# Reordering a recommendation tower's tail and its stretch behind the lookups

## What was changed

- `WHOLE_TILES` is 1: the second tile's rows are gathered unit by unit as well, so that each of its Grams needs its own chunk. From chunk 8 (10 before) on ScalarE does all copies of turned chunks.
- The last looked-up vector is copied in two parts: samples 0 to 127 by VectorE, and the other 384 by ScalarE behind `copy_twice(0)`. Gram 0 waits for the first part only. `copy_twice(1)` stands behind Gram 4 (5 before).
- In `ORDER` turn 8 goes behind Gram 2, turn 9 behind Gram 4, the first dense part ahead of Gram 4, turn 17 behind Gram 12 and the dense part of the third tile.
- Gram 14 goes ahead of the last turn (19), layer 2 of the third tile behind Gram 15 and the dense part of the last tile, its layer 3 behind layer 2 of the last tile; these use `ps_g` and a second `h2`, and ScalarE copies that `y`. ScalarE itself copies turn 19 ahead of Gram 14.
- The fold of a tile's last Gram goes to the start of the next Gram's step on VectorE.

```diff
@@ -50,7 +50,8 @@
 FIRST_HOT = 1 + GATHERED
 WARM_UP = (6, 5)
 TILES = BATCH // P
-WHOLE_TILES = TILES // 2
+LAST = TILES - 1
+WHOLE_TILES = 1
 WIDE = GATHERED % 4
 STREAMED = GATHERED - WIDE
 FIRST_STREAMED = 1 + WIDE
@@ -76,7 +77,7 @@
 CHUNK_STARTS = (*range(0, FIRST_HOT, CHUNK), FIRST_HOT)
 CHUNKS = len(CHUNK_STARTS) - 1
 assert CHUNKS == 1 + UNITS
-ACT_FROM = 2 * CHUNKS
+ACT_FROM = 2 * CHUNKS - 2
 
 EARLY = HOT - 1
 H1, H2 = 512, 256
@@ -84,13 +85,13 @@
 L2_ORDER = (0, 2, 1, 3)
 L1_DVE, L1_ACT = (0, 2), (1, 3)
 
-ORDER = (("gram", 0), ("turn", 7), ("gram", 1), ("turn", 8), ("gram", 2), ("turn", 9), ("gram", 3),
-         ("gram", 4), ("dense", 0), ("pairs a", 0), ("turn", 10), ("gram", 5), ("pairs b", 0), ("turn", 11), ("gram", 6),
+ORDER = (("gram", 0), ("turn", 7), ("gram", 1), ("gram", 2), ("turn", 8), ("gram", 3), ("dense", 0),
+         ("gram", 4), ("turn", 9), ("pairs a", 0), ("turn", 10), ("gram", 5), ("pairs b", 0), ("turn", 11), ("gram", 6),
          ("layer 2", 0), ("turn", 12), ("gram", 7), ("layer 3", 0), ("gram", 8), ("dense", 1), ("pairs a", 1), ("turn", 13),
          ("gram", 9), ("pairs b", 1), ("turn", 14), ("gram", 10), ("layer 2", 1), ("turn", 15), ("turn", 16), ("gram", 11),
-         ("layer 3", 1), ("turn", 17), ("gram", 12), ("dense", 2), ("pairs a", 2), ("pairs b", 2), ("turn", 18),
-         ("gram", 13), ("layer 2", 2), ("turn", 19), ("gram", 14), ("layer 3", 2), ("gram", 15), ("dense", 3),
-         ("pairs", 3), ("layer 2", 3), ("layer 3", 3))
+         ("layer 3", 1), ("gram", 12), ("dense", 2), ("turn", 17), ("pairs a", 2), ("pairs b", 2), ("turn", 18),
+         ("gram", 13), ("gram", 14), ("turn", 19), ("gram", 15), ("dense", 3), ("layer 2", 2),
+         ("pairs", 3), ("layer 2", 3), ("layer 3", 2), ("layer 3", 3))
 
 
 def pair_row(i, j):
@@ -264,6 +266,10 @@
         def move_hot(copy, i):
 
             return copy(xt[:, :, FIRST_HOT + i], ps_m[:, i % 2, :])
+
+        def move_last_hot(copy, samples):
+
+            return copy(xt[:, samples, FIRST_HOT + HOT - 1], ps_m[:, (HOT - 1) % 2, samples])
 
         def move_gram(copy, n, quads):
 
@@ -292,10 +298,21 @@
 
             return t * N1 + (n + 1 if t == TILES - 1 else 2 + n % 2 * 2)
 
-        def l2_block(m):
-            return ps_m[:, m, 2 * P:3 * P]
-
-        l3_row = ps_m[0:1, 0, BANK - P:BANK]
+        def l2_block(t, m):
+
+            return ps_g[:, 0, m, 2 * P:3 * P] if t == LAST - 1 else ps_m[:, m, 2 * P:3 * P]
+
+        def l3_row(t):
+
+            return (ps_g if t == LAST - 1 else ps_m[:, None])[0:1, 0, 0, BANK - P:BANK]
+
+        def y_of(t):
+
+            return y[0:1, t * P:(t + 1) * P].rearrange("p (g q) -> p q g", q=GROUP)
+
+        def l3_of(t):
+
+            return l3_row(t).rearrange("p (q g) -> p q g", q=GROUP)
 
         block = ctx.enter_context(nc.Block())
 
@@ -341,7 +358,8 @@
             sp.dma_start(b2_sb[:], b2).then_inc(biases_landed, 16)
             for first in range(early.stop, P, SINGLY_STEP):
                 fetch_rows(first)
-            sp.wait_ge(y_dve, TILES)
+            sp.wait_ge(y_dve, TILES - 1)
+            sp.wait_ge(y_act, 1)
             sp.dma_start(out, y[:]).then_inc(y_stored, 16)
             sp.wait_ge(y_stored, 16)
 
@@ -418,7 +436,7 @@
 
                 for m in range(N2):
                     pe.wait_ge(h2_act, t * N2 + m + 1)
-                    last = pe.matmul(l3_row, w3_sb[:, m:m + 1], h2[:, m, :],
+                    last = pe.matmul(l3_row(t), w3_sb[:, m:m + 1], h2[:, t // LAST, m, :],
                                      start=(m == 0), stop=(m == N2 - 1))
                 last.then_inc(l3_done, 1)
 
@@ -456,8 +474,10 @@
                 if u == 0 and t % (TILES // 2) == 0:
                     pe.wait_ge(second_copies, 1 + t // (TILES // 2))
                 if n == 0:
-                    pe.wait_ge(hot_xt_act, (HOT + 1) // 2)
+                    pe.wait_ge(hot_xt_act, HOT // 2)
                     pe.wait_ge(hot_xt_dve, HOT // 2)
+                if n == UNITS:
+                    pe.wait_ge(hot_xt_act, HOT // 2 + 1)
                 if t >= WHOLE_TILES or u == 0:
                     needed = t * CHUNKS + (1 + u if t >= WHOLE_TILES else CHUNKS - 1)
                     pe.wait_ge(xt_dve, dve_to(needed))
@@ -477,9 +497,10 @@
                 if t == 0:
                     pe.wait_ge(w1d_landed, 16)
                     pe.wait_ge(dense_t_landed, 16)
+                    pe.wait_ge(hot_xt_act, HOT // 2 + 1)
                 else:
-                    pe.wait_ge(h2_act, t * N2)
-                    pe.wait_ge(y_dve, t)
+                    pe.wait_ge(h2_act, min(t, LAST - 1) * N2)
+                    pe.wait_ge(y_dve, min(t, LAST - 1))
                 for n in range(N1):
                     pe.matmul(l1_block(t, n), w1d_sb[:, n * P:(n + 1) * P], dense_sb[:, t * P:(t + 1) * P],
                               start=opens_bank(t, n), stop=False, skip_group_check=True)
@@ -503,12 +524,15 @@
 
                 if t == 0:
                     pe.wait_ge(w23_landed, 32)
+                if t == LAST - 1:
+                    pe.wait_ge(z_dve, TILES * UNITS - 1)
+                    pe.wait_ge(z_act, TILES * UNITS - 1)
                 pe.wait_ge(h1_dve, (t + 1) * 2)
                 for m in range(N2):
                     for n in L2_ORDER:
                         if m == 0 and n % 2:
                             pe.wait_ge(h1_act, t * 2 + n // 2 + 1)
-                        last = pe.matmul(l2_block(m), w2_sb[:, n, m * P:(m + 1) * P],
+                        last = pe.matmul(l2_block(t, m), w2_sb[:, n, m * P:(m + 1) * P],
                                          h1[:, n, :], start=(n == 0), stop=(n == L2_ORDER[-1]))
                     last.then_inc(l2_done, 1)
 
@@ -580,10 +604,9 @@
             def move_y(t):
 
                 dve.wait_ge(l3_done, t + 1)
-                dve.tensor_copy(y[0:1, t * P:(t + 1) * P].rearrange("p (g q) -> p q g", q=GROUP),
-                                l3_row.rearrange("p (q g) -> p q g", q=GROUP)).then_inc(y_dve, 1)
-
-            dve.memset(h2[:], 0.0).then_inc(h2_zeroed, 1)
+                dve.tensor_copy(y_of(t), l3_of(t)).then_inc(y_dve, 1)
+
+            dve.memset(h2[:, 0], 0.0).then_inc(h2_zeroed, 1)
             dve.memset(hot_ids_r[:].bitcast(F32), 0.0).then_inc(hot_ids_zeroed, 1)
             dve.wait_ge(ident_ready, 1)
             dve.tensor_copy(select[:], ident[:, 0:HOT, None].broadcast_to([P, HOT, HOT_P])).then_inc(select_ready, 1)
@@ -607,19 +630,18 @@
                     dve.wait_ge(looked_up, i)
                     move_hot(dve.tensor_copy, i - 1).then_inc(hot_xt_dve, 1)
                 move_chunks(range(i - 2, i - 1) if i >= 2 else ())
-            if (HOT - 1) % 2:
-                dve.wait_ge(looked_up, HOT)
-                move_hot(dve.tensor_copy, HOT - 1).then_inc(hot_xt_dve, 1)
+            dve.wait_ge(looked_up, HOT)
+            move_last_hot(dve.tensor_copy, slice(0, P)).then_inc(hot_xt_dve, 1)
             move_chunks(range(HOT - 2, EARLY))
             def gram_out(n):
 
                 if n == 1:
                     dve.wait_ge(second_landed, 16)
-                if n % UNITS >= 1:
+                if n >= 1:
                     fold(n - 1)
                 dve.wait_ge(gram_done, n + 1)
                 move_gram(dve.tensor_copy, n, (0, 1)).then_inc(z_dve, 1)
-                if n % UNITS == UNITS - 1:
+                if n == TILES * UNITS - 1:
                     fold(n)
 
             def layer_1_out(t):
@@ -638,7 +660,7 @@
                     move_chunks((i,))
                 elif step in ("pairs", "pairs a"):
                     layer_1_out(i)
-                elif step == "layer 3":
+                elif step == "layer 3" and i != LAST - 1:
                     move_y(i)
 
         @block.scalar
@@ -680,9 +702,6 @@
                     act.wait_ge(looked_up, i)
                     move_hot(act.copy, i - 1).then_inc(hot_xt_act, 1)
                 move_chunks(range(i - 2, i - 1) if i >= 2 else ())
-            if (HOT - 1) % 2 == 0:
-                act.wait_ge(looked_up, HOT)
-                move_hot(act.copy, HOT - 1).then_inc(hot_xt_act, 1)
             move_chunks(range(HOT - 2, EARLY))
             def gram_out(n):
 
@@ -701,7 +720,7 @@
 
                 for m in range(N2):
                     act.wait_ge(l2_done, t * N2 + m + 1)
-                    act.activation(h2[:, m, :], l2_block(m), ACT.Relu, bias=b2_sb[:, m:m + 1]).then_inc(h2_act, 1)
+                    act.activation(h2[:, t // LAST, m, :], l2_block(t, m), ACT.Relu, bias=b2_sb[:, m:m + 1]).then_inc(h2_act, 1)
 
             def copy_twice(half):
 
@@ -713,11 +732,17 @@
                                     xt[:, samples, TWICE[first]:TWICE[first] + end - first])
                 last.then_inc(second_copies, 1)
 
+            last_turn, last_but_one = ("turn", TILES * CHUNKS - 1), ("gram", TILES * UNITS - 2)
+            swapped = {last_turn: last_but_one, last_but_one: last_turn}
+
```

(17 more changed lines are left out.)

## What the kernel has to compute

```python
e = jnp.stack([tbl_0[ids[:, 0]], tbl_1[ids[:, 1]], ...], axis=1)
combined = jnp.concatenate([e, r_dense_x[:, None, :]], axis=1)      # 512 x 27 x 128
interact = jnp.einsum('bfd,bgd->bfg', combined, combined)
z = interact[:, _TRIU_I, _TRIU_J].reshape(512, -1)                  # 351 pairs
h = jnp.concatenate([z, r_dense_x], axis=1)
h = jnp.maximum(h @ W_top1 + b_top1, 0.0)                           # 479 -> 512
h = jnp.maximum(h @ W_top2 + b_top2, 0.0)                           # 512 -> 256
y = h @ W_top3
```

## The kernel as it stood

| | us |
|---|---|
| median of 3 runs (116.11 to 118.25) | 116.38 |
| profiled execution | 116.26 |
| its span | 114.4 |
| TensorE matmul busy | 104.3 (91%) |
| VectorE busy | 83.5 (73%) |
| ScalarE busy | 87.4 (76%) |
| Gram copies on VectorE, 128 of 258 ns | 33.0 |
| Gram copies on ScalarE, 128 of 260 ns | 33.2 |
| indirect DMA issues on GpSimd, 32 + 31 in the two streamed groups | 62.2 |
| end of GpSimd's last indirect DMA issue, by the timeline at | 94.76 |
| end of the last burst of DMA activity before the output, at about | 95.5 |
| idle time of ScalarE just before its copies of Gram 5 (at 63.89) | 1.29 |

### One profiled run, no edit

One profiled execution on the slowest core, in us unless ns is written; L12 is line 12 of the kernel. 1 busy time (PEld: TensorE's weight loads), 2 busy tenths in 40 slices (PEclk: granted clock), 3 DMA queues, 4 the chain that ended last, 5 costly groups with the idle time before them and its releaser, 6 DMA issues.

```text
span 114.4 us, 2491 instructions
## 1 busy us (share of the span) xinstructions
PE 104.3 (91%) x706; PEld 91.0 (80%) x706; DVE 83.5 (73%) x226; ACT 87.4 (76%) x209; POOL 71.1 (62%) x77
## 2 busy tenths in 40 slices
PE   5999999999999989779599989979999899996692
PEld 5967787787877766779599989869998799985690
DVE  5299979999998991389999664783874971959411
ACT  5399999999999996098965699962998943978031
POOL 2777777678777777777767777776777771000000
PEclk9999999999999999999999999999999999999999
DMA  4894563827254367941211211121121121000000
GB/s 52 249 247 117 159 210 86 228 53 224 84 190 154 121 185 188 353 139 60 60 47 47 75 47 47 56 63 51 48 73 50 46 66 32 0 0 0 0 0 1
DMA packets 6131, 11.17 MB, mean 98 GB/s; under 512 B 2308, under 2 KB 3589, under 8 KB 6118
## 3 DMA queue, kind: packets, MB, share of 16 engines
q1 hardware_dynamic: 3830, 6.35, 18.9%
q0 software_dynamic: 2272, 4.66, 14.7%
q10 hardware_dynamic: 16, 0.02, 0.1%
HBM read 11.01 MB, written 0.00 MB: 96 GB/s over the span
## 4 chain that ended last, share of the span: by engine, by line
PE 36%; ACT 33%; DVE 21%; issue 8%; ACTq 0%; DVEq 0%
DVE z L278 12%; PE ps_g L471 11%; ACT distance L672 10%; PE ps_m L491 7%; ACT onehot L677 7%; ACT hi L657 6%; ACT z L278 5%; PE ps_m L511 5%; DVE z L573 3%; PE ps_m L413 3%; PE ps_t L450 3%; PE ps_t L390 3%; DVE onehot L602 2%; PE ps_m L484 2%; ACT xt L712 1%
## 5 line engine op out<-in xcount | busy, mean ns | idle before, releaser
L278 DVE COPY z<-ps_g 32x56 f32<-32x56 f32 x128 | 33.0, 258 | 12.6 <-PE ps_g L471 11.0
L278 ACT COPY z<-ps_g 32x56 f32<-32x56 f32 x128 | 33.2, 260 | 11.4 <-PE ps_g L471 9.9
L361 POOL DMA_INDIRECT rows<-streamed_table_dram,row_numbers x32 | 32.9, 1028 | 9.8 <-issue 9.8
L379 POOL DMA_INDIRECT rows<-streamed_table_dram,row_numbers x31 | 29.3, 944 | 9.4 <-issue 9.4
L471 PE MATMUL ps_g<-xt 128*128 128x112 f32 x256 | 31.4, 276 | 2.0 <-DVE z L278 1.2
L471 PEld LDWEIGHTS ps_g<-xt 128*128 128x128 f32 x256 | 29.8, 192 | 3.0 <-issue 2.8
L602 DVE TENSOR_TENSOR onehot<-ps_g,codes_sb 125x1024 fp32r<-125x1024 f32 (+1 forms) x16 | 23.0, 1476 | 2.1 <-PE ps_g L395 2.1
L413 PE MATMUL ps_m<-onehot,hi 125*128 125x512 f32 x64 | 18.6, 418 | 0.6 <-DVE onehot L602 0.3
L672 ACT ACTIVATE distance<-ps_g,codes_sb 125x512 f32<-125x512 f32 x24 | 14.8, 697 | 2.2 <-PE ps_g L395 1.8
L413 PE MATMUL ps_m<-onehot,lo 125*128 125x512 f32 x64 | 15.9, 391 | 0.0
L413 PEld LDWEIGHTS ps_m<-onehot,hi 125*128 125x128 f32 x64 | 10.8, 188 | 6.1 <-DVE onehot L602 2.0
(11 more groups left out here) (39 smaller groups left out, 79.6 us busy)
## 6 DMA issues: line engine op xcount, KB each, us to landing
table<-tbl_dram SPq DMA_DIRECT2D x8, 448.0 KB
rows<-streamed_table_dram SPq DMA_DIRECT2D x128, 0.5 KB
rows<-streamed_table_dram,row_numbers POOLq DMA_INDIRECT x63, 2.5
w1p_sb<-w_pairs_dram SPq DMA_DIRECT2D x1, 768.0 KB, 6.6
w_sb<-w_dram SPq DMA_DIRECT2D x1, 512.0 KB
table<-tbl_dram SPq DMA_DIRECT2D x8, 52.0 KB
rows<-r_dense_x_dram SPq DMA_DIRECT2D x1, 256.0 KB, 5.9
w1d_sb<-w_dense_dram SPq DMA_DIRECT2D x1, 256.0 KB
```

The lines of the kernel that those rows point to most:

```text
L278: last = copy(dst, src)
L361: pool.indirect_dma_start(out=rows[:, t, f, :], out_offset=None, in_=streamed_table, in_offset=bass.IndirectOffsetOnAxis(ap=row_numbers[:, ...
L379: pool.indirect_dma_start(out=rows[:, t, FIRST_STREAMED + at, :], out_offset=None, in_=streamed_table, in_offset=bass.IndirectOffsetOnAxis ...
```

## Timing with the edit

The kernel now needs 2.7% less time.

The changed kernel takes 113.0 us (median of 5 runs, 112.84 to 113.64) against 116.27 us: the ratio is 0.973, with an interval of 0.9695 to 0.9766. Its profiled execution took 113.0 us with a span of 110.9 us, 3.5 us under the span before.

What follows compares the result with a forecast made beforehand. VectorE, ScalarE and a nearly full TensorE were taken to set the pace in turns after the lookups. 1.3 + 1.0 + 1.3 - 0.1 = 3.5 us off 116.38 gave 112.9, with slip 113.0 us; range 112.1 to 114.6.

Steps and rivals of the forecast that it cites:

- -0.1 at the very end: At the end of the kernel: layer 3 of the third tile adds up to 0.1 us.
- Gram 0 earlier by the split of the last vector's copy: Start: VectorE copies a quarter of the last looked-up vector, some 0.3 us instead of 1.01, so Gram 0 gains 0.7 us.
- turn 8 off VectorE: Start, up to the first pairs: turn 8's copy (0.69 us, hardly overlapped) leaves VectorE's chain, a gain of 0.6 us.
- 1.0 us from the second copies: Middle: ScalarE's 1.56 us of second copies move before Gram 5, where it idled 1.29 us; 1.0 us gained.
- layer 2 into TensorE's wait for the last fold: End: third tile's layer 2 (1.96 us) fills part of TensorE's 1.55 us wait; 1.3 us gained, VectorE then binding.
- Gram 14 and the last turn about 1.8 us earlier: End: both come about 1.8 us earlier; last rows land near 96 at the earliest, just not holding up the last turn.
- The way to the other side: Up to the first pairs: ScalarE becomes the chain and late rows stop the turns, 117 us; slower given 0.03.

## Afterwards

### Why the prediction was right, and what in it was not

The kernel became 3.3 us faster, 116.27 to 113.0 us, because waits between TensorE and the two copying engines were shortened on the chain of work that sets the end. Some copies went from VectorE to ScalarE; no work was left out. The two largest causes are the fold that no longer stands ahead of the y copy (with it put back alone the kernel took 114.46 us, 1.1 us more in the trace) and the tail, in which layer 2 of the third tile fills TensorE's wait for the last fold (with the tail put back alone it took 114.28 us, 1.3 us more, less the 0.13 us that the new tail costs at the end). The forecast was 113.0 us, made of 1.3 us in the start, 1.0 in the middle, 1.3 in the end and -0.1 at the very end; the traces of the two kernels give 1.17, 1.11, 1.31 and -0.13. That the middle came out is luck, as shown below.

- **Start: Gram 0 earlier by the split of the last vector's copy, 0.7 us.** Right: 0.70 us between the two traces, and with VectorE copying all 512 samples again the kernel took 113.71 us instead of 113.0, the 0.7 us being there at every stage up to the end. Other executions with the split copy started Gram 0 up to 0.3 us later, so 0.6 us is nearer to the middle. A quarter of the samples takes more than a quarter of the time, 0.37 against 1.01 us, so a copy has a fixed part: by a straight line through these two, 0.16 us, from 1.01 - 0.37 = 0.64 us for 384 samples and so 0.21 for 128. The Trainium skill has such a fixed part as well ("VectorE: DVE Perf Modes", the section on the TRN2 errata: for a copy from PSUM 120 cycles plus one an element at 0.96 GHz). By it 128 elements would take about 258 ns, an estimate; the copy measured 370 ns, and that decides. Most of the difference is in the time of an element, 1.67 ns here (0.64 us for 384).
- **Start: turn 8 off VectorE, 0.6 us.** Right in kind, and too large by the traces: with turn 8 back in its place and on VectorE the kernel took 113.56 us, 0.56 more, and the stretch from Gram 0 to the first pairs took 13.69 us and not 13.30, so 0.39 us; before against after the stretch gained 0.47. The copy's 0.69 us were taken at nearly their whole length. In the kernel before, the next Gram's copies on VectorE started 0.97 us after those of the Gram ahead had ended, with this copy and a fold in between, and 0.56 us after them in the changed kernel, with the fold alone: the fold overlapped the copy a little, and without the copy it starts 0.1 us behind the Gram copies.
- **Middle: 1.0 us from the second copies.** The size came out (1.11 us in the two traces), but this step failed: it gave the whole gain to ScalarE's second copies in their new place, and they make 0.5 us of it, at most 0.8. With these copies put back behind Gram 5, the kernel took 113.84 us, 0.84 more, and lost 0.5 us in the trace. With the fold of a tile's last Gram put back ahead of the y copy, it took 114.46 us and lost 1.12 us in the trace, 0.58 at the second tile's layer 1 and 0.54 at the third's, with TensorE waiting 0.91 us for y and not 0.34. The prediction named the wait for y, 0.71 us, and did not see that the diff takes a fold out of VectorE's order right ahead of it. The chain of the kernel before shows it: it runs through ScalarE's Gram copies up to 74.26, then through the fold (74.29) and the y copy (74.75), to layer 1 at 75.27. The fold moved alone, in the kernel before, brought this layer 1 forward by 0.58 us, and the spans at the full clock went from 114.3 to 113.3 us.
- **Middle: what hid the fold's gain.** The second copies and the fold make 1.54 us in the traces up to the third tile's layer 1. 0.43 us are given back right behind it, where turn 17 (4 transposes, 0.44 us of TensorE's time) now stands, while TensorE before did it in time that otherwise was partly idle. The two errors, one part not seen and one return not seen, nearly cancel, which is luck: 1.5 - 0.4 = 1.1. The move of turn 17 is likely no waste. With the fold alone changed in the kernel before, turn 17 in its old place came at 88.25 after a wait of 0.45 us for its rows. In the changed kernel its old place would be at 86.13, and GpSimd ends the issue of its last rows at 85.93; at the 2.1 us from issue to turn of that run, TensorE would have waited about 1.9 us, an estimate. A kernel with turn 17 alone put back was not tried.
- **End: layer 2 into TensorE's wait for the last fold, 1.3 us.** Right: 1.31 us, and with the tail put back the kernel took 114.28 us and 1.33 us more in the stretch from Gram 13 to the last pairs. Layer 2 alone takes 1.96 us; not all of that came through, since the copying engines bind next. As the engine that binds there the prediction named VectorE. The chain that ended last goes through ScalarE from 95.01 to 100.04 (Gram 13's copies, the last turn's 0.62 us, Gram 14's copies), and then through VectorE. The two are 0.1 us apart (VectorE ends Gram 14's copies at 99.94), so the size stands.
- **End: Gram 14 and the last turn about 1.8 us earlier, the last rows just in time.** Half right. GpSimd ends its last issue at 94.66, and the last turn runs at 96.59 with no wait for the rows. But the last turn did not come earlier against its stage: it runs 3.56 us behind Gram 13's start, 3.58 us in the kernel before, since Gram 14 took the place of layer 2 ahead of it. Only Gram 14 moved up. A turn 1.8 us earlier in its stage would have come near 94.8, and the prediction itself had the rows there near 96 at the earliest: that they held nothing up is right for another reason than the one it gave.
- **Do the parts add up?** Taken one by one from the traces, they give 0.71 (split copy) + 0.39 (turn 8) + 0.49 (second copies) + 1.12 (fold) + 1.33 - 0.13 (tail) - 0.43 (turn 17) = 3.48 us, against 3.46 us between the two traces. They are in different stretches, each one on the chain, so they add. What was not put back alone, such as the second tile's rows by unit, is left with no more than 0.1 us in a stretch. The match to 0.02 us is closer than the parts are known: each comes from one execution, and the start of Gram 0 alone differs by 0.3 us.
- **The way to the other side, ScalarE overloaded, 117 us.** Not seen: ScalarE's busy time rose from 87.4 to 89.7 us, and it still waits 1.1 to 1.3 us before three Grams' copies.

### What to carry to other kernels

In a kernel where engines take turns in binding, compare the start of the same work in both traces stage by stage, and undo the parts of a change one at a time: here the total was forecast to 0.1 us, by luck, while one term was about half of what was said and another, larger one was missing. Read an in-order engine's list for what stands ahead of an instruction that another engine waits for: moving one 0.43 us fold behind a 0.37 us copy gained 0.5 to 0.6 us twice, with no work added. An earlier stage also asks earlier for its data; check it against the pace of whoever fetches them.

### What was not expected of the hardware

The wait of TensorE ahead of the last pairs, 1.55 us, can cost more than its length. In the profiled executions of two kernels that keep it (the tail put back, and the fold alone), the clock fell behind it; in that of the kernel before, which has it too, it did not. The view of windows of the kernel with the fold alone; columns are the stretch, busy time (and instructions) of each engine, the granted clock, the transfers' share and GB/s:

```profile
103.00:106.00 3.00, 1.13 (x8) 0.97 (x8) 2.79 (x15) 1.97 (x8) 0.00 (x0) 1.00 0.00 0
106.00:110.00 4.00, 3.96 (x20) 3.96 (x21) 0.37 (x2) 0.37 (x1) 0.00 (x0) 0.57 0.00 0
```

And of the kernel before, behind the same wait:

```profile
106.00:110.00 4.00, 3.22 (x28) 3.22 (x29) 1.32 (x6) 0.61 (x2) 0.00 (x0) 1.00 0.00 0
```

In the kernel with the fold alone TensorE was busy 1.13 us from 103 to 106, with 1.55 us idle in one piece, and then its clock was granted at 0.57 on average from 106 to 110 us, most of it at the lower level of 1.2 GHz and not 2.4: the same 12 matmuls took 2.92 us there, and 1.60 us in the changed kernel. In the kernel before, the 3 us ahead of the last pairs have the same wait and 1.15 us of busy time, and the 12 matmuls behind them took 1.60 us at the full clock. So the wait goes ahead of the fall but does not bring it every time: 3 of 10 executions with the tail put back, 4 of 10 with the fold alone and 5 of the 28 of the kernel before whose clock is on record have a lower mean clock, 0.985. What decides in which, no run here shows. The 21 executions of the changed kernel and of the four experiments that keep its tail, which waits 0.45 us in that place, all have a mean clock of 1.0. The Trainium skill says that idle stretches of TensorE bring its clock back to the throttled level ("TensorE: Matmul & The Clock Gate", the section on the HAM clock gate); the two falls agree, and the kernel before shows that a stretch like theirs can also pass without one.

Where it happens it costs about 1.6 us: the spans with the fold alone are 113.2 to 113.6 us at the full clock and 114.9 to 115.3 us with the fall. The medians of the two kernels above contain such executions, which is why their spans at the full clock stand beside them.
